# Half of the loads of x through ScalarE's queue

## The chip, the cores and the metric

One Trainium2 chip, 8 cores, all running the same program on two images each. The time is that of one execution on the device, in microseconds, of the slowest of the 8 cores. The kernel before takes 348.09 us (median of 3 executions, 347.91 to 348.64).

## The reference

Input x is 16 images of 64 channels of 128 x 128 float32. Layer 0 takes a two-dimensional Hartley transform, mixes the lowest 20 x 20 modes over the channels, transforms back, smooths with a 9-tap Gaussian along all four axes (images and channels too) and sets a band of columns to zero:

```python
x_ht = dht_2d(x)
out_ht = zeros.at[:, :, :20, :20].set(compl_mul2d(x_ht[:, :, :20, :20], w1))
y = gaussian_smoothing_4d(dht_2d(out_ht) / (H * W)) * mask
```

Layer 1 is a residual block on that result: batch norm, 3 x 3 convolution, batch norm, PReLU, 3 x 3 convolution, batch norm, plus the input, PReLU. All of it is float32.

## The kernel before, in words

Each core computes two images. The Gaussian along the image axis reaches four images to either side, so a core reads ten images (edge images repeated), 41.9 MB in all, and smooths them while it transforms. The host lays x out as 32 slices of two channels: slice n is 128 partitions (image rows) by 10 images x 2 channels x 128 columns, 1.31 MB. A slice is moved in two halves of 640 KB, one for five images each (`XS = 2`), into a ring of five slices in SBUF (`XR = 5`, tile `ring`).

The first stage is a loop over the 32 slices on four engines, each with its own order written out by hand and semaphores between them:

- SyncE only issues transfers. Its order is: two tables, the 64 halves of x (`load`, L307 to L315), the parameters of the norms and the table of the second transform (L321 to L323), ten pieces of the mixing weights into the same ring (L324), then convolution weights and constants (L326 to L329). From slice 5 on, a half waits at L314 until VectorE has finished with the same half of the slice five before (`x_lo_ready`). All these go through SyncE's DMA queue (q1 in the profile).
- ScalarE rounds each half to the matmul's reduced type (`x_hi`, L463), after waiting for the half's transfer (L461), and for slice n-2 to have been used up (L459), since `x_hi` has two buffers. After both halves of slice n it copies the finished row transform of slice n-1 out of PSUM (`take_rows`, L451), which waits for TensorE to be through with slice n-1.
- VectorE computes the rest `x_lo = ring - x_hi` of each half (L713), which frees the half of the ring, and copies turned rows (L702).
- TensorE does 20 products with `x_hi` (L963), ten for each half, two transposes of the slice before (L944), and ten products with `x_lo` (L969), in PSUM banks that alternate.

When all slices are through, TensorE runs a few products that only keep it busy (L952), then the second transform (L983, with the table loaded at L323), then the mix with the ten pieces of weights in the ring (L1000); later come the smoothing over channels, the transform back and the two convolutions. GpSimd prepares the convolution weights meanwhile (L401 to L425); VectorE waits for them at L885, before L799. The stores at the end go through SyncE (image 0, and half of image 1) and through ScalarE (the other half of image 1, L645; q10 in the profile).

The change touches `load` on SyncE, ScalarE's loop over slices (L456 to L465), and a new `load` on ScalarE.

Of the kernel before, what the change touches and what calls it, by code (L numbers as in the profile page):

```python
# [25 lines left out]
XC, XR, XS = 2, 5, 2  # L26
NX = C // XC
XL = XC * BI * N
# [66 lines left out]
CONV1_FIRST = {-4: (4,), -3: (5, 6), -2: (7,), -1: (8,)}  # L95

FILL = 4

SCATTERED_BY_ACT, SCATTERED_BY_DVE = ((0, 0), (0, 1), (1, 0)), ((1, 1),)

# [12 lines left out]
def conv_seq_kernel(nc, x, wmix, wconv, pcol, prow, fwd, f2tab, cblur, ytab, lift, rowfun, ident, out):  # L113
    with ExitStack() as ctx:
        def sem(name):
            return ctx.enter_context(nc.semaphore(name))

        def sb(name, shape, dt=F32, stack=ctx):
            return stack.enter_context(nc.sbuf_tensor(name, shape, dt))
# [39 lines left out]
        ring = sb("ring", [128, XR, XL], stack=first)  # L159
# [31 lines left out]
        x_lo_ready = sem("x_lo_ready")  # L191
        x_in = [[sem(f"x_in{s}_{h}") for h in range(XS)] for s in range(XR)]
# [106 lines left out]
        def store_rows(engine, b, t, rows):  # L299

            dst = out[b][:, t * C + rows.start:t * C + rows.stop, :]
            engine.dma_start(dst.rearrange("c h w -> c (h w)"),
                             obuf[t * C:(t + 1) * C, b, rows].rearrange("p h w -> p (h w)")).then_inc(stored[b], 16)

        @block.sync
        def _(sp):
            def load(n):  # L307

                src = x[n] if n < NX else wmix[:, (n - NX) * XL:(n - NX + 1) * XL]
                for h in range(XS):  # L310
                    part = slice(h * XL // XS, (h + 1) * XL // XS)
                    if n >= XR:

                        sp.wait_ge(x_lo_ready, XS * (n - XR) + h + 1)  # L314
                    sp.dma_start(ring[:, n % XR, part], src[:, part]).then_inc(x_in[n % XR][h], 16)  # L315

            sp.dma_start(fwd_sb[:, :], fwd).then_inc(fwd_in, 16)
            sp.dma_start(ident_sb[:, :], ident).then_inc(ident_in, 16)
            for n in range(NX):
                load(n)  # L320
            for dst, src in ((pcol_sb[:, :], pcol), (prow_sb[:, :, :], prow)):  # L321
                sp.dma_start(dst, src).then_inc(norm_in, 16)
            sp.dma_start(f2_sb[:, :], f2tab).then_inc(f2_in, 16)  # L323
            for n in range(NX, NX + WCUT):  # L324
                load(n)
            for dst, src in ((w_f[:, :, :, :], wconv), (rowfun_sb[:, :, :], rowfun)):  # L326
                sp.dma_start(dst, src).then_inc(prep_in, 16)
            for dst, src in ((cblur_sb[:, :], cblur), (ytab_sb[:, :], ytab), (lift_sb[:, :], lift)):
                sp.dma_start(dst, src).then_inc(consts_in, 16)  # L329


            for written in cols_out:
                sp.wait_ge(written, G)
            for part in range(FILL):
                sp.wait_ge(mid_ready[part // (FILL // 2)], part % (FILL // 2) + 1)
                rows = slice(part * C // FILL, (part + 1) * C // FILL)
                for t in range(2):
                    store_rows(sp, 0, t, rows)

            sp.wait_ge(last_mid_ready, FILL)  # L340
            for written in cols_out:
                sp.wait_ge(written, G * B)
            for part in range(FILL):
                store_rows(sp, B - 1, 0, slice(part * C // FILL, (part + 1) * C // FILL))
            for b, count in enumerate((2 * FILL, 2 * FILL)):
                sp.wait_ge(stored[b], 16 * count)
# [96 lines left out]

        @block.scalar
        def _(act):
            def take_rows(n):

                act.wait_ge(x_used, n + 1)
                if n >= 2:
                    act.wait_ge(turned, n - 1)  # L450
                act.activation(rows_sb[:, n % 2], bank[0:BF, n % 2, 0:XW], ACT.Copy).then_inc(rows_ready, 1)  # L451
# [4 lines left out]
            for n in range(NX):  # L456
                if n >= 2:

                    act.wait_ge(x_used, n - 1)  # L459
                for h in range(XS):  # L460
                    act.wait_ge(x_in[n % XR][h], 16 * (n // XR + 1))  # L461
                    part = slice(h * XL // XS, (h + 1) * XL // XS)
                    act.activation(x_hi[:, n % 2, part], ring[:, n % XR, part], ACT.Copy).then_inc(x_hi_ready, 1)  # L463
                if n > 0:
                    take_rows(n - 1)  # L465
            take_rows(NX - 1)
            act.wait_ge(inv_ready, 1)
            act.activation(root[:, :], inv[:, :], ACT.Sqrt).then_inc(root_ready, 1)
# [851 lines left out]
```

## Time and profile before

| | |
|---|---|
| median of 3 executions | 348.09 us (347.91 to 348.64) |
| profiled execution | 348.05 us |
| its span on the slowest core | 346.5 us (the eight cores: 344.2 to 346.5) |
| mean granted TensorE clock, by core | 0.957 to 0.969 |
| busy in the span: TensorE, VectorE, ScalarE, GpSimd | 85%, 71%, 63%, 30% |
| half slices of x | 64 of 640 KB, 16.6 us from issue to landing (median) |
| behind x on SyncE, in this order | 7, 320 and 487 KB (norm parameters, transform table), 10 x 640 KB (mixing weights) |

The time of the profiled execution and its span differ by 1.5 us that lie outside the first and last instruction. Everything below is from that execution, on core 2, the slowest. Times are from the start of the span. In rows of the timeline and of the chain of waits, the first number is the start, the second the duration; `PEclk` is the clock that was granted to TensorE as a share of the full 2.4 GHz; the DMA share is the mean busy share of the core's 16 DMA engines.

### The profile page before, as it was taken

The numbers are of one execution on the slowest core, as the hardware profiler recorded it, in microseconds if no ns is written. First come the engines' busy times: TensorE is split into PE (matmuls) and PEld (weight loads), VectorE is DVE, ScalarE is ACT, GpSimd is POOL, SyncE is SP. The second block draws the span as 40 slices with busy tenths as digits, with TensorE's granted clock in tenths as the row PEclk, the third lists the DMA queues.
The fourth block names the chain that finished last, engine by engine and source line by source line (L and its number), as shares of the span: only waits on it lengthen the run. The fifth ranks groups of instructions, "written<-read, shape, count | busy, mean of one in ns | idle before, by whom it ended". The sixth has DMA issues, their size and how long they took to land.

```text
span 346.5 us, 6900 instructions; the slowest of 8 cores (344.2 to 346.5 us)
## 1 busy us (share of the span) xinstructions
PE 294.0 (85%) x2322; PEld 282.4 (81%) x2322; DVE 244.9 (71%) x356; ACT 217.9 (63%) x317; POOL 102.7 (30%) x116
## 2 busy tenths in 40 slices
PE   0899997999998999999988989999999978896400
PEld 0799897999998989899977879989999967796300
DVE  0588785788897888465556289999977799976500
ACT  2676675777667775100036587979887998956700
POOL 8000000000000000042880266447734566662300
PEclk9999998999999999999999999999999999988955
DMA  5999999999999999993000000000000009500087
GB/s 147 330 329 336 321 343 344 313 339 345 335 329 343 318 345 302 349 322 108 1 3 0 1 2 0 2 3 1 2 0 2 1 18 289 183 0 0 3 225 259
DMA packets 13402, 59.70 MB, mean 172 GB/s; under 512 B 1724, under 2 KB 2488, under 8 KB 12344
## 3 DMA queue, kind: packets, MB, share of 16 engines
q1 hardware_dynamic: 13048, 57.16, 50.0%
q10 hardware_dynamic: 320, 2.10, 1.9%
q8 instruction: 20, 0.33, 0.4%
q14 instruction: 14, 0.11, 0.2%
HBM read 50.87 MB, written 8.39 MB: 171 GB/s over the span
## 4 chain that ended last, share of the span: by engine, by line
PE 37%; DMA 24%; DVE 18%; ACT 7%; issue 6%; POOL 1%; SPq 1%; DVEq 1%; POOLq 0%; ACTq 0%
DMA ring<-in_x_dram 24%; PE bank L963 7%; PE bank L1076 7%; PE bank L1000 6%; DVE v_lo L821 5%; PE bank L1126 4%; PE bank L969 3%; PE bank L983 3%; DVE x_lo L713 2%; ACT obuf L557 2%; DVE y L851 2%; PE bank L1112 2%; DVE act_f L810 2%; ACT x_hi L463 2%; DVE y L841 2%
## 5 line engine op out<-in xcount | busy, mean ns | idle before, releaser
L713 DVE TENSOR_TENSOR x_lo<-ring,x_hi 128x1280 fp32r<-128x1280 f32 x64 | 94.5, 1487 | 16.8 <-ACT x_hi L463 15.8
L463 ACT ACTIVATE x_hi<-ring 128x1280 fp32r<-128x1280 f32 x64 | 81.4, 1274 | 37.1 <-DMA ring<-in_x_dram 36.2
L963 PE MATMUL bank<-x_hi,fwd_split 128*80 128x256 f32 x640 | 85.8, 286 | 15.5 <-ACT x_hi L463 15.1
L963 PEld LDWEIGHTS bank<-x_hi,fwd_split 128*80 128x80 f32 x640 | 78.2, 152 | 18.9 <-issue 18.7
L1126 PE MATMUL bank<-v_hi,w_hi 128*128 128x256 f32 x144 | 43.9, 305 | 9.6 <-DVE v_lo L823 4.2
L557 ACT ACTIVATE obuf<-y,coef 64x256 f32<-64x256 f32 (+2 forms) x60 | 41.8, 696 | 8.6 <-DVE y L851 8.0
L969 PE MATMUL bank<-x_lo,fwd_split 128*80 128x256 f32 x320 | 44.8, 287 | 0.0
L278 POOL TENSOR_TENSOR xx<-hbuf 64x40 f32<-64x40 f32 (+1 forms) x8 | 2.7, 340 | 141.6 <-ACT hbuf L473 138.7
L1126 PE MATMUL bank<-v_lo,w_hi 128*128 128x256 f32 x144 | 41.6, 289 | 0.0
L1126 PE MATMUL bank<-v_hi,w_lo 128*128 128x256 f32 x144 | 41.6, 289 | 0.0
L969 PEld LDWEIGHTS bank<-x_lo,fwd_split 128*80 128x80 f32 x320 | 37.9, 150 | 0.0
L1126 PEld LDWEIGHTS bank<-v_hi,w_hi 128*128 128x128 f32 x144 | 28.5, 198 | 11.1 <-issue 10.8
L364 POOL TENSOR_TENSOR v_f<-act_f 128x512 f32<-128x512 f32 x18 | 22.3, 1240 | 39.1 <-DVE act_f L810 39.1
L821 DVE TENSOR_TENSOR v_lo<-v_f,v_hi 128x1024 fp32r<-128x1024 f32 x18 | 27.6, 1531 | 4.3 <-ACT v_hi L581 4.1
L1126 PEld LDWEIGHTS bank<-v_lo,w_hi 128*128 128x128 f32 x144 | 28.6, 198 | 0.2
L1126 PEld LDWEIGHTS bank<-v_hi,w_lo 128*128 128x128 f32 x144 | 28.5, 198 | 0.0
L374 POOL TENSOR_TENSOR pq<-m 128x256 f32<-128x256 f32 x18 | 16.8, 933 | 30.5 <-ACT m L592 23.3
L702 DVE COPY tbuf<-bank 128x160 f32<-128x160 f32 x32 | 14.4, 449 | 12.3 <-PE bank L944 12.3
L1000 PE MATMUL bank<-xx,ring 128*128 128x112 f32 x200 | 22.5, 275 | 0.0
L810 DVE SCALAR_TENSOR_TENSOR act_f<-neg,coef,bank 128x512 f32<-128x512 f32 x18 | 13.3, 739 | 13.0 <-ACT neg L551 13.0
L1000 PEld LDWEIGHTS bank<-xx,ring 128*128 128x128 f32 x200 | 22.4, 192 | 0.0
L581 ACT ACTIVATE v_hi<-v_f 128x1024 fp32r<-128x1024 f32 x18 | 19.0, 1056 | 2.8 <-PE bank L1151 1.6
(128 smaller groups left out, 500.3 us busy)
## 6 DMA issues: line engine op xcount, KB each, us to landing
ring<-in_x_dram SPq DMA_DIRECT2D x64, 640.0 KB, 16.6
ring<-in_wmix_dram SPq DMA_DIRECT2D x10, 640.0 KB, 19.6
out_dram<-obuf SPq DMA_DIRECT2D x12, 512.0 KB, 5.9
out_dram<-obuf ACTq DMA_DIRECT2D x4, 512.0 KB, 11.0
w_f<-in_wconv_dram SPq DMA_DIRECT2D x1, 768.0 KB
f_sb<-in_f2tab_dram SPq DMA_DIRECT2D x1, 487.0 KB, 18.7
prow_sb<-in_prow_dram SPq DMA_DIRECT2D x1, 320.0 KB, 17.7
fwd_sb<-in_fwd_dram SPq DMA_DIRECT2D x1, 220.0 KB, 2.8
```

Of the source, the lines that this page charges most:

```text
L364: pool.tensor_tensor(v[:, :, 0:4:3, :], a[:, :, 0:N].rearrange("p e (h s) -> p e s h", s=2), a[:, :, 2:2 + N].rearrange("p e (h s) -> p e ...
L463: act.activation(x_hi[:, n % 2, part], ring[:, n % XR, part], ACT.Copy).then_inc(x_hi_ready, 1)
L557: last = act.activation(dst, src, ACT.Copy, scale=sign)
L581: last = act.activation(v_hi[:, at:at + 4], v_f[:, (G * b + j) % AR], ACT.Copy)
L713: dve.tensor_tensor(x_lo[:, n % 2, part], ring[:, n % XR, part], x_hi[:, n % 2, part].bitcast(F32), ALU.subtract).then_inc(x_lo_ready, 1)
L810: dve.scalar_tensor_tensor(a[:, :, 1:1 + N], neg1[:, :].rearrange("p (e h) -> p e h", e=4), C1, bank[:, Z1_BANK, :].rearrange("p (e h) -> ...
L821: last = dve.tensor_tensor(v_lo[:, at:at + 4], v_f[:, n % AR], v_hi[:, at:at + 4].bitcast(F32), ALU.subtract)
L963: pe.matmul(full, fwd_split[:, t, i * NF:i * NF + BF], x_hi[:, n % 2, i * XW:(i + 1) * XW], start=i + t == 0, stop=False)
L969: last = pe.matmul(full, fwd_split[:, 0, i * NF:i * NF + BF], x_lo[:, n % 2, i * XW:(i + 1) * XW], start=False, stop=i == BI - 1)
L1000: last = pe.matmul(flat[:, at:at + MIX_WIDE], ring[:, n % XR, m * 128:(m + 1) * 128], xx[cut][:, x_at:x_at + MIX_WIDE], start=True, stop=True)
L1076: last = pe.matmul(bank[:, z_bank(b, n), 0:12 * NP], w[:, 2 * kh + t, :], v[:, 12 * k + t:12 * k + t + 12, :], start=m == 0, stop=m == len ...
L1126: last = pe.matmul(halves[m], w[:, 2 * m + t, :], v[:, at:at + 4, m, :], start=t == 0 and k == 0 and m == ms[0], stop=t == 1 and k == 2 an ...
```

## The change

SyncE skips the second half (index 1) of every slice from 5 to 31, and ScalarE issues it instead. ScalarE does so in its loop over slices: in the round of slice n (n from 1 to 27), after `take_rows(n - 1)`, it waits until VectorE has finished with the second half of slice n-1, and issues the second half of slice n+4 into its ring buffer. The first five slices and the mixing weights stay with SyncE in both halves. The semaphores that tell that a half has landed are the same.

```diff
+BY_ACT = (1,)
...
                 for h in range(XS):
+                    if h in BY_ACT and XR <= n < NX:
+                        continue
                     part = slice(h * XL // XS, (h + 1) * XL // XS)
                     if n >= XR:
...
         @block.scalar
         def _(act):
+            def load(n):
+
+                for h in BY_ACT:
+                    part = slice(h * XL // XS, (h + 1) * XL // XS)
+                    act.wait_ge(x_lo_ready, XS * (n - XR) + h + 1)
+                    act.dma_start(ring[:, n % XR, part], x[n][:, part]).then_inc(x_in[n % XR][h], 16)
+
...
                 if n > 0:
                     take_rows(n - 1)
+                if XR <= n + XR - 1 < NX and n > 0:
+                    load(n + XR - 1)
             take_rows(NX - 1)
```

## Rows read from the trace of the kernel before

**Rows 1.** page part 4, chain that ended last: shares by line

```profile
DMA ring<-in_x_dram 24%; PE bank L963 7%; PE bank L1076 7%; PE bank L1000 6%; DVE v_lo L821 5%; PE bank L1126 4%; PE bank L969 3%; PE bank L983 3%; DVE x_lo L713 2%; ACT obuf L557 2%; DVE y L851 2%; PE bank L1112 2%; DVE act_f L810 2%; ACT x_hi L463 2%; DVE y L841 2%
```

**Rows 2.** windows of core 2: stretch, busy by engine, PEclk, DMA share, GB/s

```profile
30.00:135.00 105.00, 100.57 (x846) 98.18 (x845) 86.45 (x81) 73.86 (x79) 0.00 (x0) 0.98 0.99 331
...
140.00:145.00 5.00, 4.91 (x40) 4.36 (x40) 2.98 (x7) 0.42 (x1) 0.00 (x0) 1.00 1.02 347
```

**Rows 3.** page part 5, groups: busy us, mean ns, idle before, releaser

```profile
L463 ACT ACTIVATE x_hi<-ring 128x1280 fp32r<-128x1280 f32 x64 | 81.4, 1274 | 37.1 <-DMA ring<-in_x_dram 36.2
...
L713 DVE TENSOR_TENSOR x_lo<-ring,x_hi 128x1280 fp32r<-128x1280 f32 x64 | 94.5, 1487 | 16.8 <-ACT x_hi L463 15.8
```

**Rows 4.** timeline around x: start us, us, engine line, idle before

```profile
8.76 1.27 ACT L463 ACTIVATE x_hi<-ring 128x1280 fp32r<-128x1280 f32 x1 [2.99 <-DMA ring<-in_x_dram]
...
16.48 0.36 ACT L451 ACTIVATE rows_sb<-bank 80x256 f32<-80x256 f32 x1
...
27.38 1.28 ACT L463 ACTIVATE x_hi<-ring 128x1280 fp32r<-128x1280 f32 x1 [1.05 <-DMA ring<-in_x_dram]
...
58.34 2.31 PE L963 MATMUL bank<-x_hi,fwd_split 128*80 128x256 f32 x10 [1.68 <-ACT x_hi L463]
...
135.24 1.28 ACT L463 ACTIVATE x_hi<-ring 128x1280 fp32r<-128x1280 f32 x1 [1.07 <-DMA ring<-in_x_dram]
```

**Rows 5.** chain of waits after 66 us: start us, us, what

```profile
66.24 2.35 PE bank L963 x20
...
69.92 2.35 PE bank L963 x20
...
118.27 16.89 DMA ring<-in_x_dram
...
136.66 1.39 PE bank L963 x10
...
138.19 1.18 PE bank L969 x10
...
141.18 9.58 PE bank L983 x84
...
150.76 22.36 PE bank L1000 x200
```

**Rows 6.** SP's issues of x, ns: min/median/max; then us to landing

```profile
L315 SPq DMA_DIRECT2D ring<-in_x_dram x64: 327/328/1723, 2.0 to 118.3; - x64
...
ring<-in_x_dram SPq DMA_DIRECT2D x64, 640.0 KB, 16.6
```

**Rows 7.** DMA queues, 330 to 332 us: packets, MB, share

```profile
q1 hardware_dynamic: 34, 0.28, 65.2%
```

**Rows 8.** DMA queues, 334 to 335 us

```profile
q10 hardware_dynamic: 27, 0.22, 98.8%
```

**Rows 9.** DMA queues, 336 to 337 us

```profile
q1 hardware_dynamic: 37, 0.26, 87.2%
```

**Rows 10.** ACT's last stores, issue ns; GB/s in 0.45 us slices from 329

```profile
L302 ACTq DMA_DIRECT2D out_dram<-obuf x4: 559/1710/2398, 329.6 to 333.7; - x4
...
GB/s 0 0 0 109 182 291 237 73 273 219 273 273 255 255 328 382 273 364 346 364 291 419 309 346 346 291 401 346 346 437 291 291 237 200 146 73 55 0 0 0
```

**Rows 11.** behind x: f2, the last wmix piece, POOL's weights, DVE's need

```profile
f_sb<-in_f2tab_dram SPq DMA_DIRECT2D x1, 487.0 KB, 18.7
...
119.92 0.74 SPq L323 DMA_DIRECT2D f_sb<-in_f2tab_dram  x1
...
L315 SPq DMA_DIRECT2D ring<-in_wmix_dram x1: 327/327/327, 138.2 to 138.2; - x1
...
DMA to landing us min/median/max: 20.5/20.5/20.5
...
177.58 2.36 POOL L417 TENSOR_TENSOR w_lo<-w_g,w_hi 128x1024 fp32r<-128x1024 f32 x1
...
185.69 0.78 DVE u_lo L799
```

## The prediction

> **What bounds the kernel now.** I read the page's chain first: a quarter of the span is one link, the transfer of x into the ring [rows 1]. Then the windows of the stage in which x is loaded: from 30 to 135 us the 16 DMA engines are 0.99 busy at 331 GB/s, with TensorE at 100.6 of 105 us close behind [rows 2]. The groups say the same from the consumer's side: ScalarE's split of a half slice (L463) waits 36.2 us in all for the ring's transfer, and VectorE's (L713) then waits for ScalarE [rows 3]. So the stage runs at the pace of the transfers, and the pace follows from the timeline: the first half slice is taken at 8.76 us, the last at 135.24 [rows 4], 63 halves in 126.5 us, 2.0 us a half, 4.0 a slice. TensorE alone needs less: slices that follow each other without a gap start at 66.24 and 69.92, 3.68 us apart [rows 5].
>
> The chain tells how the stage ends [rows 5]. The last half slice was issued at 118.27 and landed 16.89 us later, at 135.2; then come ScalarE's split (1.28), ten products, the transposes and ten more products, and TensorE is through with x at 138.19 + 1.18 = 139.4. After a few filler products the second transform starts at 141.18 and the mix at 150.76, back to back on TensorE. So what x loses at its end is lost by the kernel, unless something behind it was waiting anyway.
>
> **What changes in the queue.** Nothing is added to the bytes: 27 of the 64 half slices are issued by ScalarE instead of SyncE. A wait on VectorE's counter moves with each, and costs nothing: where ScalarE now stands, behind its own evacuation of the slice before, TensorE has already consumed what that counter counts. What does change is the order in which halves land, because the transfers of SyncE stand in a long line: a half lands 16.6 us (median) after its issue, about 8 halves later [rows 6]. A half that is issued through another queue need not stand at the end of that line. The trace of before has one place with both queues full, the last stores. There the first 512 KB to move are SyncE's alone (0.28 MB from 330 to 332 us) [rows 7], then ScalarE's alone (0.22 MB from 334 to 335) [rows 8], then mostly SyncE's again [rows 9]: the queues take turns, about a DMA at a time. I take it that they will take turns for x as well, whatever the length of SyncE's line. The Trainium skill (DMA: Bandwidth & Descriptors, section "Queues, rings and completion order") says that each DMA engine goes round the queues that have work, a packet at a time; by that rule ScalarE's half is served next and not last, and the alternation of the stores agrees with it.
>
> Step 1, the switch. ScalarE issues its first half, the second of slice 5, after the evacuation that ends at 16.48 + 0.36 = 16.8 us [rows 4]. SyncE's line then still holds the rest of slice 2, slices 3 and 4, and first halves behind them. The turns put one half of slice 5, 6 or 7 ahead of about every second half of 2, 3 and 4, each worth 2.0 us. Carried through with 2.0 us for a half served alone and 4.0 for one that shares, slice 3 is whole at 27.0 us, slice 4 at 31.0 where it was taken at 27.38 [rows 4], 3.6 us late, and ScalarE's halves of slices 5 to 7 are ahead by nearly two halves.
>
> Step 2, the lead lasts. From slice 5 on each slice wants one half from each queue, so with both queues full both move one half in 4.0 us and neither catches up. How far ahead can ScalarE's queue be? Its half of slice n+4 is issued when slice n has been split and the rows before it evacuated: 2 x 1.27 + 0.36 + some 0.5 of waits, 3.4 us after slice n is whole. Bytes flow about 1 us after an issue (the first store, issued at 329.6, shows none before the fourth slice of 0.45 us from 329) [rows 10], and sharing takes 4.0: it lands 8.4 us after slice n, 0.4 us after slice n+2. So at most 1.9 halves lie in the ring that nobody wants yet. If ScalarE is late once, its queue is empty for a moment, SyncE's moves, and the lead shrinks for good; it doesn't grow back. I take 1.6, what the hand-made sequence settles at around slice 9 (where it makes the slice 3.1 us late), with 0 and 1.9 as the ends. In the middle of the stage this costs nothing by itself: the engines wait 3.2 us longer once, and the ring keeps four or five first halves waiting in SyncE's line, so the DMA engines stay full.
>
> Step 3, the end. All bytes of x still land by 135.2, as before. But slice n now needs 1.6 halves more than before to have landed: slice 29 is whole at 135.2 - 8.0 + 3.2 = 130.4 instead of 127.2, and the missing first halves of 30 and 31 then come quickly, with SyncE's queue alone. TensorE can't follow: it has three slices to do from 130.4 + 0.04 + 1.28 + 0.14 = 131.9 on, 3 x 3.68 = 11.0 us, and ends at 142.9 instead of 139.4: 3.5 us. With a lead of 0 both halves of slice 31 land together at 135.2, and TensorE ends at 136.7 + 3.68 = 140.4: 1.0 us. With 1.9 it ends at 143.5: 4.1 us. VectorE (2 x 1.487 us a slice and a short copy [rows 3]) keeps up with 3.68.
>
> Step 4, costs that hide. The issue itself took SyncE 0.33 us in this stage (at the start up to 1.7) [rows 6]; 27 of them stand on ScalarE, whose work of 2 x 1.274 + 0.36 = 2.9 us a slice [rows 3, 4] leaves 1.1 of the 4.0. TensorE's gaps at the switch may bring its clock down, as a gap of 1.68 us did at 58.34, where ten products took 2.31 us (1.39 at the end) [rows 4, 5]; at 0.3 us of slack a slice that is made good long before slice 29.
>
> Step 5, what lies behind x. The table of the second transform was issued at 119.92 and landed 18.7 us later, at 138.6; the transform starts at 141.18 [rows 5, 11]. It stays behind the last first half in SyncE's line and lands at about the same time. The last piece of the mixing weights landed at 138.2 + 20.5 = 158.7, and the mix, begun at 150.76 with 2.24 us for a tenth, wants it at 170.9. GpSimd's weights are ready at 179.9, wanted at 185.7 [rows 5, 11]. All have room, so the 3.5 us go through to the end undiminished.
>
> The sum: the profiled execution took 348.05 us (its span 346.5 and 1.5 around it; the median of three is 348.09). 348.05 + 3.5 = 351.5.
>
> **Rivals.**
> Served in order of issue. The stores were issued alternately, so they can't exclude it. Then the transform's table (487 KB), the smaller constants (327 KB) and a piece of the mixing weights (640 KB), issued by SyncE right after its last first half, go ahead of ScalarE's last half: 1.49 MB, 4.5 us at 331 GB/s [rows 2, 11]. TensorE is through with x 4.5 us later: 352.5.
>
> A higher rate, the case on the other side. If one queue's line keeps the DMA engines from more, a second raises the rate of this stage. For it: 347 GB/s were seen from 140 to 145 us [rows 2], so 331 is no ceiling. Against it: that was one queue too, and the stores, with two queues, show no higher level (most slices between 255 and 382) [rows 10]. Price: 126.5 x (1 - 331/347) = 5.8 us off the landing of the last half, at most, less 1.0 to 3.5 for the order: 2.3 to 4.8 faster, 343.3 to 345.8, say 344.5. It decides from a rate of about 340, where the gain is the 3.5 that the order costs.
>
> No difference: the lead dies out early and the last halves land in the old order, 348.05. The slack of the ring speaks for it; the 1.0 us of two halves landing together speaks against. The Trainium skill (DMA: Bandwidth & Descriptors, section "Issuing engines are not separate DMA queues") says that DMAs of several engines interleave on the same 16 DMA engines and that issuing from more of them saves only the time of issuing. By that alone the time stays at 348.05, since SyncE's issues delay nothing here; it is this rival, and it leaves the order of landing aside.
>
> ScalarE held up by its issues. The stores took it 0.56 to 2.4 us each, median 1.7 [rows 10]. Above 1.1 us ScalarE becomes the bound; at 1.7 it loses 0.6 x 27 = 16 us, 364. Against it: SyncE's issues in this stage are short with 8 halves in line, and ScalarE's line has one.
>
> **Chances and range.** Turns with a lead 0.52 (351.5; its own range 349.0 to 352.2), order of issue 0.10 (352.5), higher rate 0.20 (344.5), no difference 0.12 (348.05), held up 0.06 (364). A measurement of this kernel tells 0.2%, 0.7 us, from nothing. Faster 0.21, same 0.14 (the rival and a little of the lowest lead), slower 0.65. The range, 345.0 to 353.5, leaves out most of the held-up case and the larger half of the higher rate.
>
> **What would show it.** Slices 3 and 4 taken later than before, by 2 to 4 us; then both halves of a slice split back to back, the first waiting for the ring and the second not; the last landing at 135 us still, and TensorE without a gap over the last three slices, through with x near 143. If the last landing is clearly earlier than 135, the rate rose and I am wrong; if the second half is the one waited for, the lead is the other way round; if the mix waits for its weights, step 5 fails.

## The result and the profile after

The changed kernel took 351.53 us (median of six runs, 350.39 to 352.20), the kernel before 348.34 beside it (six runs, 347.91 to 349.10). The ratio is 1.0089, with an interval of 1.0069 to 1.0109: 3.2 us slower. The profiled execution took 352.2 us, 350.6 of them the span of its slowest core, core 3.

The page of the changed kernel, which is that of core 4, 0.1 us shorter than core 3: the span, the granted clock in 40 slices (8.8 us each), the DMA queues (packets, MB, share of 16 engines), the start of the chain's shares by line, two groups.

```profile
span 350.5 us, 6900 instructions; the slowest of 8 cores (347.2 to 350.6 us)
...
PEclk9998999999999999999999999999999999996855
...
q1 hardware_dynamic: 9160, 39.47, 34.9%
q10 hardware_dynamic: 4208, 19.79, 16.4%
...
DMA ring<-in_x_dram 28%; PE bank L1091 6%; PE bank L1015 6%; PE bank L978 5%; DVE v_lo L836 5%; PE bank L1141 4%; PE bank L998 3%; ACT obuf L572 2%; DVE y L866 2%; ACT x_hi L476 2%; DVE x_lo L728 2%; PE bank L1127 2%; PE bank L984 2%; DVE act_f L825 2%; DVE y L856 2%
...
L728 DVE TENSOR_TENSOR x_lo<-ring,x_hi 128x1280 fp32r<-128x1280 f32 x64 | 93.0, 1488 | 26.0 <-ACT x_hi L476 25.9
L476 ACT ACTIVATE x_hi<-ring 128x1280 fp32r<-128x1280 f32 x64 | 78.5, 1267 | 44.1 <-DMA ring<-in_x_dram 42.2
```

The work is the same and the transfer of x is still the largest link, 28% of the chain where it was 24% [rows 1]. ScalarE's split waits 42.2 us for the ring's transfer instead of 36.2 [rows 3]. q10, ScalarE's queue, now moves x too. The rate of the stage did not change (windows of core 3; columns as in rows 2):

```profile
30.00:135.00 105.00, 98.97 (x832) 95.41 (x831) 84.70 (x78) 70.39 (x78) 0.00 (x0) 0.99 0.99 331
```

331 GB/s, as before [rows 2]. Over all cores, from 10 us to 5 us before the last half of x lands, it is 332 against 333. So a second queue buys no bandwidth here. The Trainium skill (DMA: Bandwidth & Descriptors, section "Issuing engines are not separate DMA queues") says that DMAs of several engines run on the same 16 DMA engines, and the rate agrees with it. What changed is the order, first seen at the switch (ScalarE's timeline, core 2: start, duration, idle before):

```profile
26.14 1.27 ACT L476 ACTIVATE x_hi<-ring 128x1280 fp32r<-128x1280 f32 x1 [2.10 <-DMA ring<-in_x_dram]
...
31.59 1.28 ACT L476 ACTIVATE x_hi<-ring 128x1280 fp32r<-128x1280 f32 x1 [1.44 <-DMA ring<-in_x_dram]
...
35.72 1.27 ACT L476 ACTIVATE x_hi<-ring 128x1280 fp32r<-128x1280 f32 x1 [2.59 <-DMA ring<-in_x_dram]
```

These are the second halves of slices 3 and 4 and the first of slice 5. Slice 4 was taken at 27.38 before [rows 4]: it is 4.2 us later. Why is seen on core 3, in the first issue of ScalarE and two of SyncE's before it (last line of each: us from issue to landing):

```profile
L457 ACTq DMA_DIRECT2D ring<-in_x_dram x1: 393/393/393, 16.2 to 16.2; - x1
...
DMA to landing us min/median/max: 9.3/9.3/9.3
...
L321 SPq DMA_DIRECT2D ring<-in_x_dram x2: 669/702/735, 7.7 to 8.5; - x2
...
DMA to landing us min/median/max: 21.8/22.7/23.5
```

ScalarE's half was issued at 16.2 and landed at 25.5. SyncE's halves of 7.7 and 8.5 us were issued about eight microseconds earlier and landed 4.0 and 6.5 later, at 29.5 and 32.0.

The end of x on core 3: TensorE's timeline.

```profile
132.84 2.55 PE L978 MATMUL bank<-x_hi,fwd_split 128*80 128x256 f32 x20 [0.79 <-ACT x_hi L476]
...
136.55 2.50 PE L978 MATMUL bank<-x_hi,fwd_split 128*80 128x256 f32 x20
...
140.22 2.52 PE L978 MATMUL bank<-x_hi,fwd_split 128*80 128x256 f32 x20
...
142.68 1.39 PE L984 MATMUL bank<-x_lo,fwd_split 128*80 128x256 f32 x10
...
145.13 0.33 PE L959 MATMUL bank<-ident_sb,rows_sb 80*128 80x80 f32 x2 [0.37 <-ACT rows_sb L464]
```

TensorE waits for slice 29 until 132.84 and then does three slices without a gap. x is no longer done soon after its last half lands: TensorE is the one that is late. On the mean of the eight cores the last half lands at 135.5 instead of 134.4, the last ten products of x start at 140.8 instead of 137.3, and the second transform at 144.3 instead of 140.5.

In the second set of the runs below (marked * in the table) the cores of one die ran at a lower clock, with the kernel before as well, so figures of that set are means over the other die's four cores, and executions of the other sets in which that happened are left out of the table's means.

### The profile page after: what moved, and what is told of

It reads as the page before. It is cut to its first block, busy times and chain, and to the rows that moved or that the text cites. A ratio compares the mean times of both kernels' runs of the same rounds, so it can differ in the third digit from the quotient of the medians.

```text
span 350.5 us, 6900 instructions; the slowest of 8 cores (347.2 to 350.6 us)
## 1 busy us (share of the span) xinstructions
PE 294.2 (84%) x2322; PEld 281.8 (80%) x2322; DVE 244.9 (70%) x356; ACT 215.1 (61%) x317; POOL 103.8 (30%) x116
## 4 chain that ended last, share of the span: by engine, by line
PE 33%; DMA 28%; DVE 18%; ACT 7%; issue 6%; POOL 1%; DVEq 0%; SPq 0%; POOLq 0%; ACTq 0%
DMA ring<-in_x_dram 28%; PE bank L1091 6%; PE bank L1015 6%; PE bank L978 5%; DVE v_lo L836 5%; PE bank L1141 4%; PE bank L998 3%; ACT obuf L572 2%; DVE y L866 2%; ACT x_hi L476 2%; DVE x_lo L728 2%; PE bank L1127 2%; PE bank L984 2%; DVE act_f L825 2%; DVE y L856 2%
## 5 line engine op out<-in xcount | busy, mean ns | idle before, releaser
L728 DVE TENSOR_TENSOR x_lo<-ring,x_hi 128x1280 fp32r<-128x1280 f32 x64 | 93.0, 1488 | 26.0 <-ACT x_hi L476 25.9
L476 ACT ACTIVATE x_hi<-ring 128x1280 fp32r<-128x1280 f32 x64 | 78.5, 1267 | 44.1 <-DMA ring<-in_x_dram 42.2
L978 PE MATMUL bank<-x_hi,fwd_split 128*80 128x256 f32 x640 | 84.4, 286 | 18.3 <-ACT x_hi L476 17.9
L978 PEld LDWEIGHTS bank<-x_hi,fwd_split 128*80 128x80 f32 x640 | 77.4, 152 | 22.7 <-issue 22.2
L1141 PE MATMUL bank<-v_hi,w_hi 128*128 128x256 f32 x144 | 43.5, 302 | 10.6 <-DVE v_lo L838 4.3
L1141 PEld LDWEIGHTS bank<-v_hi,w_hi 128*128 128x128 f32 x144 | 28.2, 196 | 11.9 <-issue 11.6
L866 DVE SCALAR_TENSOR_TENSOR y<-y,pcol_sb 128x512 f32<-128x512 f32 x18 | 16.8, 933 | 4.8 <-DVE y L856 3.7
```

What stands on the lines that cost most here:

```text
L728: dve.tensor_tensor(x_lo[:, n % 2, part], ring[:, n % XR, part], x_hi[:, n % 2, part].bitcast(F32), ALU.subtract).then_inc(x_lo_ready, 1)
L866: dve.scalar_tensor_tensor(y3[:, n % 2], y2[:, n % 2], A2, y2[:, n % 2], ALU.mult, ALU.max).then_inc(y3_ready, 1)
L978: pe.matmul(full, fwd_split[:, t, i * NF:i * NF + BF], x_hi[:, n % 2, i * XW:(i + 1) * XW], start=i + t == 0, stop=False)
L1141: last = pe.matmul(halves[m], w[:, 2 * m + t, :], v[:, at:at + 4, m, :], start=t == 0 and k == 0 and m == ms[0], stop=t == 1 and k == 2 an ...
```

## Experiments

Two theories were set against each other after the result. **Order**: the time comes from the order of landing at the end of x. **Cost**: it comes from the issues on ScalarE, from a second queue or from more transfers in flight; the texts recorded before each run call it cost-per-issue or two queues, and add a third, that the time is lost at the switch and never made good. In the table each kernel has its time against the kernel before beside it, and three marks of its profiled execution, as means over its cores: when the last half of x landed (issue plus time to landing), when the last ten products of x began, and the difference, that is how far TensorE was behind the transfers. The time of the changed kernel with the rest held back is worked out from its ratio. Kernels marked * are those of the second set; their time is the mean span of cores 4 to 7, less the 345.80 of the kernel before on these. That is another measure than the time of the slowest core, which grows more when the cores differ more, so the second column has it for all kernels: the mean span of cores 4 to 7 over the executions, less 345.8.

The marks are of one execution each, and these scatter by some tenths. The marked one of the kernel before has a mean span over its cores of 345.4 us where its executions beside the runs average 345.8, that of the changed kernel 349.2 against 348.4. So the marked pair is 3.8 us apart, the executions at large 2.6.

| kernel | time | cores 4 to 7 | last half | last products | behind |
|---|---|---|---|---|---|
| before | | | 134.4 | 137.3 | 2.9 |
| changed | +3.2 | +2.6 | 135.5 | 140.8 | 5.3 |
| split for slices 5 to 19 only | +0.9 | 0.0 | 135.3 | 138.3 | 2.9 |
| split for slices 25 to 31 only | +5.4 | +4.2 | 135.6 | 142.0 | 6.3 |
| split from slice 0 | +4.4 | +3.0 | 136.4 | 141.2 | 4.8 |
| first halves by ScalarE * | +3.3 | +3.3 | 136.5 | 141.4 | 4.9 |
| changed, again * | +2.9 | +2.9 | 135.6 | 140.3 | 4.7 |
| changed, rest held back | +3.7 | +3.4 | 134.6 | 139.8 | 5.2 |
| before, rest held back | +0.6 | +0.2 | 134.3 | 137.7 | 3.4 |
| all of x by ScalarE * | -0.35 | -0.35 | 133.8 | 137.0 | 3.2 |
| before + 27 tiny by ScalarE | +2.8 | +1.9 | 136.6 | 139.5 | 2.9 |
| before + 27 tiny by SyncE * | +2.5 | +2.5 | 136.6 | 139.6 | 3.0 |
| before + 27 of 512 B rows by SyncE | +4.0 | +2.7 | 136.9 | 139.8 | 2.9 |

**Where the split lies.** The first kernel ends it at slice 19, the second begins it at slice 25.

```
+LAST_BY_ACT = 20        # in place of NX in SyncE's and ScalarE's conditions
```

> ScalarE issues the second halves of slices 5 to 19 only; from 20 on SyncE issues both, as before. Order theory (the loss is made at the end, where TensorE still has slices to do that are whole too late): the lead is used up by about slice 22, TensorE has 0.3 us of slack a slice and is back with the transfers before slice 31, so the time is that of the kernel before, within 0.7 us; the last half lands at 134 to 135.5 us and the second transform starts near 141. Cost-per-issue theory (each half through ScalarE costs time): 15 of 27 issues, 15/27 of 3.2 = +1.8 us. Loss-at-the-switch theory (the 6 us of starved TensorE and lower clock at 20 to 40 us are never made good): +3.2 us.

Measured: 349.24 us, ratio 1.0028 (1.0009 to 1.0048). With one queue at the end TensorE is 2.9 us behind again, as before, though 15 halves went through ScalarE. What is left is 0.9 us in the landing of the marked execution; over all its executions the mean span of cores 4 to 7 is that of the kernel before.

```
+FIRST_BY_ACT = 25       # in place of XR in both conditions
```

> ScalarE issues the second halves of slices 25 to 31 only; up to 24 SyncE issues both. Order theory: the halves of 25 to 27 jump ahead of slices 22 to 24 and there is no time left for the lead to shrink or for TensorE to make it good: +3 to +5 us, at least as much as with all 27. Cost-per-issue theory: 7 of 27 issues, +0.8 us. Loss-at-the-switch theory: about +3.2 us, as the switch is the same (it can't be told from the order theory by this run, only by the one that stops at slice 19).

Measured: 353.83 us, ratio 1.0151 (1.0135 to 1.0166): seven halves through ScalarE cost more than 27. TensorE on core 5:

```profile
118.67 4.08 PE L979 MATMUL bank<-x_hi,fwd_split 128*80 128x256 f32 x20 [2.52 <-ACT x_hi L477]
...
144.75 1.38 PE L985 MATMUL bank<-x_lo,fwd_split 128*80 128x256 f32 x10
...
147.94 2.33 PE L999 MATMUL bank<-f_sb,tbuf 128*128 128x92 f32 x19
```

There is no gap between the first two of these lines. The switch made the slice at 118.67 late, and seven slices at 3.68 us each [rows 5] against 4.0 of the transfers win back little. On this core its first 20 products also took 4.08 us where they take 2.5 elsewhere: behind the gap of 2.52 us the granted clock fell to the lower level of 1.2 GHz (window of core 5; columns as in rows 2):

```profile
119.00:122.00 3.00, 3.00 (x16) 3.00 (x16) 2.52 (x2) 3.00 (x4) 0.00 (x0) 0.50 0.96 302
```

Only cores 4 and 5 lost clock there (0.89 and 0.91 over 115 to 135 us, 1.00 on the other six), and they are the slowest, 351.7 and 351.9 us; the other six are 5.5 to 6.2 us behind. So part of the 5.4 us of the slowest core is the clock, and the mean core loses 4.2. A cost for each issue would have made this kernel the cheaper one. Together the two kernels tell that it matters where the switch and the split lie, not how many halves are moved.

**Split from slice 0.** SyncE leaves out every second half; ScalarE issues the first five ahead of its loop.

```
-                    if h in BY_ACT and XR <= n < NX:
+                    if h in BY_ACT and n < NX:
...
+            for n in range(XR):
+                load(n)
```

> ScalarE issues the second half of every slice, the first five too, ahead of its other work; so there is no long line of SyncE's to jump, and both queues start level. Order theory: the lead starts near 0, both halves of a slice land within about 1 us of each other, slices 3 and 4 are not late, and at the end only the price of both halves landing together is left, +1 to +2 us. Cost-per-issue theory: 32 issues, +3.5 us or more. Loss-at-the-switch theory: no switch, 0.

Measured: 352.74 us, ratio 1.0121 (1.0105 to 1.0137), above what was expected, with TensorE 4.8 us behind at the end. There is no switch here, but the queues don't start level either: the two tables go ahead of x in SyncE's queue. On core 0 they leave it little from 3 to 8 us (queues: packets, MB, share):

```profile
q10 hardware_dynamic: 210, 0.99, 69.0%
q1 hardware_dynamic: 263, 0.29, 25.1%
```

SyncE's half of slice 0 lands 5.2 to 7.8 us behind ScalarE's, so the first split comes at 13 to 14.7 us instead of 8.76 [rows 4]. At slice 5 the cores stand between 4.8 us of lead for ScalarE and 1.1 for SyncE; on three cores SyncE's lead then grows to 2.7 to 2.9 at slice 30, on the other five ScalarE's is 1.2 to 3.4 there. The last half is 2.0 us late as well. 43.8 MB had moved by then instead of 43.2, which is 1.6 us at 331 GB/s. How much of the miss the late start makes was not told apart.

**The other half.**

```
-BY_ACT = (1,)
+BY_ACT = (0,)
```

> ScalarE takes the first half of each slice from 5 on and SyncE the second, so the half that runs ahead is the one that is wanted first. Order theory: slices become whole as late as in the change, but TensorE can do the ten products of the first half before, some 1.2 us of the 3.2 come back: +1.5 to +2.5 us. Cost-per-issue or two-queues theory: +3.2 us as in the change, whichever half it is.

Measured: +3.3 us, more than was expected and not less than the change's own +2.9 beside it. The last half lands 0.9 us later than with the change and TensorE is as far behind. So it is not that second halves are early; whichever half goes ahead, the slice waits for the other.

> The change itself once more, beside the other three on the same chip: all theories +3.2 us (2.4 to 3.8).

This is the changed kernel without an edit, repeated on the same chip: +2.9 us, and 4.7 behind.

**Does ScalarE's issuing cost?** All 64 halves by ScalarE, in the old order; SyncE holds back what lies behind x until slice 30 is split. ScalarE issues both halves of the first five slices around its first wait and those of slice n+4 in each round.

```
-            for n in range(NX):
-                load(n)
+            sp.wait_ge(x_lo_ready, XS * (NX - 1))
...
```

> All 64 halves of x are issued by ScalarE, in the old order, so that only one queue carries x; SyncE waits with everything behind x until slice 30 is split. Order theory: the order is the old one, so the loss is gone, within 0.7 us of before. Two-queues theory (what is left of the loss is a later landing of the last half, about 1 us, because two queues are served at a time): also within 0.7 us, the last half at 134 to 135 us. Cost-per-issue theory (ScalarE's time): 64 issues of 0.33 us, more than the split's +3.2 us.

> All of x through ScalarE in the old order, with the hold, once more: on the undisturbed cores it was 0.35 us faster than before. Order theory: -0.7 to +0.5 us. Cost-per-issue theory: more than +3.2 us.

Measured: 0.35 us less on the four cores of the second set, and 348.86 us, ratio 1.0004 (0.9986 to 1.0023), in the third set. Neither the issues on ScalarE nor its queue cost anything when x goes through one queue.

**Does a second queue cost?** The kernel before, and beside each slice from 5 on a transfer of 16 rows of 56 bytes to a tile that nobody reads, through ScalarE's queue.

```
+                if XR <= n + XR - 1 < NX and n > 0:
+                    act.wait_ge(x_lo_ready, XS * (n - 1) + 2)
+                    act.dma_start(tiny[:, n, :], pcol[0:16, :]).then_inc(tiny_in, 16)
...
```

> SyncE loads all of x as before, and ScalarE issues, at the same 27 places with the same kind of wait, a transfer of 16 x 56 bytes into a tile that nobody reads. Order theory: no half of x lands in another order, so no change within 0.7 us. Cost-per-issue theory (ScalarE's time for 27 issues of 0.33 us and their waits, or a second queue being served at all): most of the +3.2 us.

Measured: 351.16 us, ratio 1.0082 (1.0058 to 1.0107): the expectation of the order theory missed. The queues from 20 to 130 us and the tiny transfers' landing, on core 5:

```profile
q1 hardware_dynamic: 7961, 36.17, 97.4%
q10 hardware_dynamic: 864, 0.03, 0.6%
...
L470 ACTq DMA_DIRECT2D tiny<-in_pcol_dram x27: 317/318/398, 17.4 to 122.1; - x27
...
DMA to landing us min/median/max: 5.0/5.8/6.6
```

They take 0.6% of the DMA engines' time and yet make the last half of x 2.2 us late. TensorE is 2.9 behind it, as before: this is no matter of the order. Two more kernels put the transfers into SyncE's own queue behind each slice, one with the same rows, one with 16 rows of 512 bytes (a tile of 128 words a row, filled from prow).

```
+                if n >= XR:
+                    sp.dma_start(tiny[:, n, :], pcol[0:16, :]).then_inc(tiny_in, 16)
...
```

> The 27 tiny transfers (16 x 56 bytes) go through SyncE's own queue, one behind each slice from 5 on, instead of ScalarE's. If the +2.8 us of the tiny issues came from a second queue being served: no change within 0.7 us here, last half landing at 134 to 135 us. If it came from the tiny packets themselves (time on the 16 DMA engines): again +2 to +3 us and a last landing near 136.5.

> As the run with 27 tiny transfers through SyncE, but each moves 16 x 512 bytes instead of 16 x 56. If the cost of the tiny ones is in packets below 512 bytes: clearly less than there, +0.7 us (27 x 8 KB at 331 GB/s) to +1.2. If every additional transfer in the line costs, whatever its size: +2.5 us again or more.

Measured: +2.5 us, and 352.47 us, ratio 1.0114 (1.0081 to 1.0146). On one measure, cores 4 to 7, the three cost 1.9, 2.5 and 2.7 us. So neither the second queue nor rows under 512 bytes are the cause; 27 added transfers in a full stage cost that by themselves. The change adds none, it moves 27 of 64, and all 64 moved cost nothing. The kernel with tiny transfers was a bad control for it.

**What goes ahead of x.** SyncE, with half the issues of x, comes earlier to the constants, the table and the mixing weights, whose bytes then compete with the last halves. Both kernels with these held back until slice 30 is split:

```
+            sp.wait_ge(x_lo_ready, XS * (NX - 1))
             for dst, src in ((pcol_sb[:, :], pcol), (prow_sb[:, :, :], prow)):
```

> The change, but SyncE holds everything behind x (norm parameters, transform table, mixing weights) until slice 30 is split, so that no other bytes can go ahead of the halves in ScalarE's queue. If the last half lands later than before because those bytes go ahead: the 1.1 us come back, +1.5 to +2.5 us instead of +3.2. If it is the lower rate or the engines running apart: no better than +3 us. Cost-per-issue theory: +3.2 us.

> The kernel before with the same hold and nothing else, as the control to it and as a version that might beat both: -0.7 to +0.3 us. If the transfers behind x arrive too late for the second transform, the transform waits and it is +1 us or more.

Measured: the changed kernel with the hold 1.0106 (1.0066 to 1.0145) of the kernel before, the kernel before with it 349.09 us, 1.0016 (0.9996 to 1.0037). In the first the last half lands at 134.6 again and x is done 1.0 us earlier than with the change, with TensorE still 5.2 behind. Part of that is lost again, since on three cores the transform now waits for its table, 0.6 to 1.6 us (core 0: TensorE's waits with total, times and longest, then the chain):

```profile
PE bank L999 <- DMA f_sb<-in_f2tab_dram: 1.1, 1, 1.1
...
138.47 6.30 DMA f_sb<-in_f2tab_dram
...
145.02 9.59 PE bank L999 x84
```

On the mean of the cores the transform starts at 143.7 instead of 144.3. The time doesn't show it: four executions with an interval of 0.8% can't tell the hold from the change's 1.0089. No kernel of these beats the one before.

## Why the forecast of 351.5 us came out, and where its steps missed

The sum was 348.05 + 3.5, all of it from the order at the end. The marked executions show two parts instead: TensorE 2.4 us further behind the last half (5.3 less 2.9), and the last half 1.1 us late. One was put too high and the other left out, so it is in part luck that the time came out. Over the executions at large the mean core loses 2.6 us, little more than the 2.4, and the slowest core 3.2; how much of the 1.1 is scatter of the one pair was not told apart. The repeat of the changed kernel has 1.0 on cores 4 to 7.

**Step 1, the switch,** went as told: second halves of slices 3 and 4 at 26.14 and 31.59, where 27.0 and 31.0 were worked out. The Trainium skill (DMA: Bandwidth & Descriptors, section "Queues, rings and completion order") lets each DMA engine go round the queues that have work; the half that overtook those issued 7.7 to 8.5 us into the run agrees with it. With work in both, core 3's queues moved 0.66 and 0.65 MB from 100 to 104 us (rows in step 2), half each, where the stores had looked like turns of a whole DMA. The overtaking rules out the rival of the order of issue, which came nearly to the same time.

**Step 2, the lead,** was mis-sized, most of all in the time from an issue to its first byte. An issue was taken to come 3.4 us after its slice is whole, to move bytes 1 us later and to land after another 4.0. The queues of core 3 show the second term at ScalarE's first issue, at 16.2 (packets, MB, share; from 16.2 to 20 us, from 20 to 21, and for comparison from 100 to 104):

```profile
q1 hardware_dynamic: 277, 1.26, 96.9%
...
q1 hardware_dynamic: 53, 0.23, 71.5%
q10 hardware_dynamic: 20, 0.10, 29.5%
...
q1 hardware_dynamic: 144, 0.66, 50.1%
q10 hardware_dynamic: 145, 0.65, 46.3%
```

Nothing of q10 moves before 20 us, 3.9 us after the issue (3.7 to 4.2 on the eight cores), though its queue held nothing else. The 1 us came from the stores, which met idle DMA engines. TensorE's timeline and ScalarE's on core 3 show the first term, and the group of ScalarE's issues (with SyncE's behind it) the rest:

```profile
118.45 1.38 PE L984 MATMUL bank<-x_lo,fwd_split 128*80 128x256 f32 x10
...
118.18 2.44 ACT L476 ACTIVATE x_hi<-ring 128x1280 fp32r<-128x1280 f32 x2 [0.96 <-DMA ring<-in_x_dram]
120.05 0.33 ACTq L457 DMA_DIRECT2D ring<-in_x_dram  x1
120.53 0.36 ACT L464 ACTIVATE rows_sb<-bank 80x256 f32<-80x256 f32 x1
...
L457 ACTq DMA_DIRECT2D ring<-in_x_dram x27: 334/334/393, 16.2 to 123.7; - x27
...
DMA to landing us min/median/max: 9.3/11.9/13.3
...
L321 SPq DMA_DIRECT2D ring<-in_x_dram x25: 327/328/328, 20.9 to 121.1; - x25
...
DMA to landing us min/median/max: 15.1/17.2/21.5
```

The issue goes out at 120.05, 1.9 us after the slice was whole, as soon as TensorE is through with the slice before (118.45 + 1.38 = 119.83) and ahead of the evacuation that precedes it in the program. From there the half takes 11.9 us and not 5; as one is issued about every 4 us, some three of ScalarE's are under way at a time. The tiny transfers, which move next to nothing, took 5.8 of the same kind: a queue of its own does not mean being served at once. Together 13.8 us after slice n, while slice n+4 is due 16.0 after it: 2.2 us, 0.6 of a half at 4.0, where 1.6 was taken. The landings on core 3 show it: ScalarE's half of slice 5 is 10.2 us ahead of SyncE's, that of slice 8 3.2, of slice 20 1.9, of slice 25 2.6. The early lead shrank as the step said it could, but further, and at slice 30 the cores go from 3.1 us ahead to 3.2 behind: on core 0 the second half is the one waited for. So the step's one direction missed, and with it that a lead doesn't grow back: on core 1 ScalarE's half is 1.9 us behind at slice 23 and 2.3 ahead at slice 26, on core 4 1.8 ahead at slice 9 and 3.2 at slice 29.

**Step 3, the end.** The mechanism held: with the split kept to the end TensorE is 4.7 to 6.3 us behind the last half, with one queue at the end 2.9 to 3.4, in every kernel tried. On core 3 the last three slices follow without a gap, as foreseen. By the step's own formula (0.3 us plus 2.0 for each half of lead) 2.4 us mean a lead of 1.0, above the 0.6 of the issues. The formula has TensorE start its last run of slices at slice 29 everywhere; its last gap in x lies between 118.4 us (core 1) and 135.1 (core 7), and cores 1 and 6, with no lead at slice 30 (0.1 and 0.4 us), are 5.2 and 4.3 us behind all the same. The other term, all bytes by 135.2 "as before", failed by 1.1 us on the mean of the cores. These are core 3's last issues of x by SyncE and by ScalarE:

```profile
L321 SPq DMA_DIRECT2D ring<-in_x_dram x1: 327/327/327, 121.1 to 121.1; - x1
...
DMA to landing us min/median/max: 16.0/16.0/16.0
...
L457 ACTq DMA_DIRECT2D ring<-in_x_dram x1: 334/334/334, 123.7 to 123.7; - x1
...
DMA to landing us min/median/max: 11.7/11.7/11.7
```

They land at 137.1 and 135.4. 43.5 MB instead of 43.2 had moved by the last half, 0.8 us at 331 GB/s, and the rest is a slightly lower rate (332.0 instead of 333.2). Holding back what lies behind x took 0.9 of the 1.1 us away. But the kernel split for slices 5 to 19 only, where nothing can overtake the last halves, was 0.9 us late too in its marked execution, while over its executions the mean core is only 0.1 us slower than before. So the bytes that go ahead are one reason that was shown at work; whether there is another, or the rest is scatter, stays open.

**Step 4, hidden costs.** An issue took ScalarE 0.33 us, as on SyncE [rows 6]; all 64 on ScalarE cost nothing, which rules out the rival of ScalarE held up. The clock fell at the switch (windows of core 3):

```profile
20.00:40.00 20.00, 15.76 (x119) 14.77 (x118) 12.45 (x12) 10.80 (x13) 0.00 (x0) 0.91 0.99 333
...
28.00:30.00 2.00, 2.00 (x11) 2.00 (x11) 1.22 (x1) 0.42 (x1) 0.00 (x0) 0.50 0.96 315
```

It is 0.50, the lower level of 1.2 GHz, from 28 to 30 us, after TensorE had waited 2.70 us for the split at 27.77, and 1.00 again from 32 on; 0.91 is the mean of the stretch, and 0.99 that over 30 to 135 us above. The kernel split until slice 19 has this switch as well and is 2.9 us behind at the end, as before: it was made good.

**Step 5, what lies behind x.** The chain of core 3 goes from TensorE's last products into the second transform with 0.3 us more of a gap, the wait for rows_sb above:

```profile
142.88 1.20 PE bank L984 x10
...
144.50 0.39 ACT rows_sb L464
...
146.18 9.57 PE bank L998 x84
155.74 9.29 PE bank L1015 x83
```

The transform's table, issued at 122.6, landed 18.3 us later at 140.9, before it was wanted, and the mix did not wait for its weights. So the loss went through, as the step has it: in the marked pair 3.8 us at the transform's start and 3.8 in the span, both on the mean of the cores.

**The rivals.** A higher rate fell with 331 GB/s. No difference fell with the ratio: the lead did shrink as that rival wanted, but what is left of it, of either sign, still puts TensorE 2.4 us further behind.

## What to carry to other kernels

Splitting the halves of one tile over two DMA queues does not speed up a stage in which the DMA engines are already full; it gives up the order of landing, and a tile is there only when its later half is. Read the loss at the stage's end: how far the consumer is behind the last transfer, with one queue and with two. A switch in the middle of a stream makes tiles late by what overtakes them, so where few tiles are left to make it good it costs more (seven halves 4.2 us on the mean core, 27 halves 2.6). And a time from issue to first byte that was read where the DMA engines were idle (1 us) doesn't hold where they are full (3.9).

## What the runs showed of the hardware

- A transfer on a second queue was neither last nor next: in the full stage the first byte of a half moved 3.7 to 4.2 us after its issue into an empty queue; 16 rows of 56 bytes took 5.8 us to land while the first queue's halves took about 17, and a half of 640 KB took 11.9.
- With work in both queues each moved half of the bytes (0.66 and 0.65 MB from 100 to 104 us). A queue with the two tables got 0.29 MB from 3 to 8 us beside 0.99 of one with halves of x, with more packets (263 against 210; split from slice 0, core 0).
- Adding 27 transfers of 16 short rows to the full stage cost 1.9 to 2.7 us on the mean of cores 4 to 7, through either queue and with rows of 56 or 512 bytes; in a queue of their own they took 0.6% of the DMA engines' time. The rate fell by 0.6 to 0.8% (with the tiny ones by ScalarE 330.5 instead of 333.2 GB/s) and 0.4 to 0.7 MB more had moved when x was in. Why is open.
- ScalarE's DMA issue at 120.05 started while its split of 2.44 us from 118.18 was still running and before the evacuation ahead of it in the program (120.53): it was not held up by the activations queued before it, but by the evacuation's wait for TensorE, which ended its slice at 119.83.
